# Tokens sorted by expert on TensorE before they are scattered, expert units in plain fp32, and linear attention on row halves

## The chip, the cores and the metric

The kernel runs on one core of a Trainium2 chip. The metric is the device time of one execution in microseconds, the median of three runs. A core has five engines that run side by side and wait for each other through semaphores: PE (TensorE: matmuls), DVE (VectorE), ACT (ScalarE), POOL (GpSimd) and SP (SyncE, which here only issues transfers). Below, "up" and "down" name the matmuls of an expert, and a "part" is one half of the tokens.

## The reference, cut to what matters

8192 tokens of 64 channels go through a convolutional position code, a conv attention, an attention pooling, then a mixture of experts, a linear attention and a second mixture. The last three are what the change touches:

```python
def _L2_ffn_ref(x, gate_w, gate_b, w1, w2, w3):      # _L3_ffn_ref is the same with other weights
    logits = jnp.einsum('bsd,de->bse', x, gate_w) + gate_b
    probs = jax.nn.softmax(logits, axis=-1)
    top_probs, top_idx = jax.lax.top_k(probs, 2)      # 2 of 16 experts for each token
    top_probs = top_probs / jnp.sum(top_probs, axis=-1, keepdims=True)
    ...
    hidden = jax.nn.silu(h1) * h2                     # h1 = x w1[e], h2 = x w2[e]: 64 -> 128
    expert_out = jnp.einsum('bseh,eho->bseo', hidden, w3)   # 128 -> 64
    return jnp.einsum('bseo,bse->bso', expert_out, dispatch)

def _L3_attn_ref(x, qkv_w, qkv_b, lunchbox, proj_w, proj_b):
    h = x @ qkv_w + qkv_b                             # 8 heads of 64: q, v
    ...
    attn = jnp.einsum('bhdn,dr->bhrd', q, lunchbox) * scale
    res = jnp.einsum('bhrd,bhdn->bhnd', attn, v)      # a gain for each channel of v
    out = res.reshape(Bsz, Nseq, Hh * D) @ proj_w + proj_b
...
t = t + _L2_ffn_ref(_ln_t(t), ...)
t = t + _L3_attn_ref(_ln_t(t), ...)
t = t + _L3_ffn_ref(_ln_t(t), ...)
```

All inputs and outputs are float32.

## The kernel before, in words

The tokens lie in SBUF as 64 tiles of 128. Two halves ("parts") of 32 tiles each go through a mixture one after the other. The program is a row of stages, each a block in which every engine has its own instruction list, with a barrier between blocks: norm, attention and pooling up to about 212 us; the first mixture (`stage_mixture`, `first=0`) to about 683; the linear attention (`stage_linear`) to about 1025; the second mixture (`first=1`) to about 1374; the output (`stage_out`).

**Routing** of a part (`route_tensor`, `route_scalar`, `route_vector`): norm; a split of each token into a high part in fp32r (TensorE's reduced fp32 format) and the low rest (L1134, L1224), kept side by side as 128 values in `HL`; transposes (L1055) and logits by fp32r matmuls (L1061); DVE finds the two best experts (L1239 to L1255); PE ranks the tokens within each expert with two matmuls (L1071); from the rank DVE works out a slot for each of a token's two copies (L1264 to L1282) and the owner of each block of 256 slots (L1286 to L1288).

**Scatter** (L1029, POOL): for each of the two copies and each tile one indirect DMA writes 128 rows of 512 bytes (high and low part) to the slots in `blocks_x` in HBM: 64 issues a part. **Gather** (L1041, POOL): 64 indirect DMAs a part bring 128 rows of 256 bytes back from `blocks_y`.

**Units**: a unit is two blocks of 256 slots, 24 units a part. SP reads the owners of the unit into registers and fetches the weights of the two experts from `WR` (L1016). ACT loads the unit's tokens (L1156), rounds the weights (L1151), moves the transposed tokens out of PSUM (L1162), applies Silu (L1167), rounds the product (L1173) and stores the result (L1177). DVE makes the low half of the weights (L1298), the product (L1305), its low half (L1311), and adds the two halves of the result (L1321). PE transposes four tiles (L1082), then does 8 up-matmuls of 256 columns (L1098) and 8 down-matmuls (L1109), each on a high or a low half.

In the first mixture the instruction lists run in the order route part 0, route part 1, units part 0, units part 1; POOL's in the order scatter 0, scatter 1, gather 0. The linear stage starts with gather 1 of the first mixture and ends beside scatter 0 of the second: its parts are `tokens(0)`, values of part 0, routing of part 0 of the next mixture (with the last combining and the norm of part 1 in between), values of part 1. In the second mixture route part 1 comes first, then scatter 1 and the units.

**Linear attention**: for each of 8 steps `k` (4 a part) and 8 heads, one plain fp32 matmul of 512 columns with block-diagonal weights `wv` gives the values (L1521); DVE adds the bias and multiplies by the gain (L1646); ACT makes the high half (L1586) and DVE the low one (L1655); the projection is 16 fp32r matmuls a step (L1534); ACT adds the bias (L1594), PE turns the result (L1547) and DVE adds it to the residual (L1664).

Combining (L1358, L1359 of `combine_quarter`) weighs the gathered rows and adds them to X. The queue lists above are written by hand; no planner orders them.

## Time and profile before

| | us |
|---|---|
| median of three runs (1460.9, 1464.16, 1465.24) | 1464.16 |
| the profiled execution | 1469.28 |
| its span, first to last instruction | 1467.4 |
| PE busy | 637.6 (43%) |
| DVE busy | 698.1 (48%) |
| ACT busy | 406.1 (28%) |
| POOL busy | 572.5 (39%) |

The profile is one execution. Its mean granted TensorE clock was 0.671 of full speed. A row of the timeline tells when an instruction started, how long it took, its engine and line, output and input with their shapes, and in brackets how long the engine had been idle and what released it. "remote" is a semaphore that no visible instruction of the trace explains at that time; "issue" is time in which the engine waited for nothing that the profile shows. A plain fp32 matmul leaves two records, an fp32r matmul and a transpose one.

### The profile page before, as it was taken

How to read it: one execution, taken by the hardware profiler on the slowest of the kernel's cores; microseconds unless marked ns; L12 is line 12 of the kernel's file. 1: busy time of each engine (PE TensorE's matmuls, PEld its weight loads, DVE VectorE, ACT ScalarE, POOL GpSimd, SP SyncE). 2: the span in 40 equal slices, each digit the busy share in tenths (PEclk: the TensorE clock that was granted, in tenths of full speed). 3: DMA queues.
4: the chain of work that ended last, by engine and by line, in shares of the span. 5: the costliest groups of instructions: out<-in, count | busy, mean ns of one | idle time of the engine just before them, and what ended most of it. 6: DMA issues, size and time to landing. Idle time of an engine off the chain costs nothing. (4 is left out here: it accounts for less than half of the span.)

```text
span 1467.4 us, 12320 instructions
## 1 busy us (share of the span) xinstructions
PE 637.6 (43%) x3397; PEld 508.0 (35%) x3397; DVE 698.1 (48%) x1125; ACT 406.1 (28%) x688; POOL 572.5 (39%) x559
## 2 busy tenths in 40 slices
PE   4977603201313940393528545247431393228400
PEld 3967503101313840382213242123321282128300
DVE  6567396404303920399316696135640392029611
ACT  2442422201203820283103231012320282028300
POOL 0424150771772057302770006720067305730375
PEclk9989655555655965596658757568565596559655
DMA  3039100211323741284210001100122284128311
GB/s 84 5 52 365 19 0 1 86 52 41 95 72 109 231 134 42 82 252 90 52 25 1 0 1 41 52 21 1 56 97 72 95 251 135 42 62 253 98 39 35
DMA packets 126200, 118.91 MB, mean 81 GB/s; under 512 B 24918, under 2 KB 111526, under 8 KB 126148
## 3 DMA queue, kind: packets, MB, share of 16 engines
q1 hardware_dynamic: 56104, 54.93, 12.3%
q10 hardware_dynamic: 53659, 38.16, 9.0%
q0 software_dynamic: 16384, 25.20, 6.0%
q8 instruction: 23, 0.38, 0.1%
q14 instruction: 30, 0.24, 0.1%
HBM read 42.73 MB, written 44.04 MB: 59 GB/s over the span
## 5 line engine op out<-in xcount | busy, mean ns | idle before, releaser
L1029 POOL DMA_INDIRECT blocks_x<-L_ffnmhl,L_ffnslot x192 | 191.7, 999 | 238.2 <-DVE L_ffnslot L1282 180.7
L1098 PE MATMUL L_ffnps<-L_ffnxt,L_ffnwr 128*128 128x256 f32 x768 | 129.3, 318 | 175.6 <-issue 149.7
L1041 POOL DMA_INDIRECT gy_last<-blocks_y,L_ffnslot x128 | 127.9, 1000 | 194.2 <-POOLq L1756 155.8
L1041 POOL DMA_INDIRECT L_ffngy<-blocks_y,L_ffnslot x128 | 122.6, 958 | 175.5 <-DMA blocks_y<-L_ffnyb 137.1
L1098 PEld LDWEIGHTS L_ffnps<-L_ffnxt,L_ffnwr 128*128 128x128 f32 x768 | 111.3, 215 | 180.5 <-issue 154.2
L1305 DVE TENSOR_TENSOR L_ffnhid<-L_ffngate,L_ffnps 128x512 f32<-128x512 f32 x96 | 65.5, 684 | 217.7 <-remote 135.4
L1109 PE MATMUL L_ffnps<-L_ffnwr,L_ffnhh 128*128 128x128 f32 x384 | 97.7, 287 | 121.0 <-DVE L_ffnhlo L1311 94.8
L1151 ACT CAST L_ffnwr<-L_ffnwb 128x640 fp32r<-128x640 f32 x96 | 69.8, 728 | 208.8 <-remote 85.3
L1109 PEld LDWEIGHTS L_ffnps<-L_ffnwr,L_ffnhh 128*128 128x128 f32 x384 | 80.6, 210 | 126.2 <-issue 125.8
L1521 PE MATMUL l_ps<-l_xT,l_wv 128*128 128x512 f32 x128 | 88.1, 785 | 79.2 <-issue 50.1
L1321 DVE TENSOR_REDUCE L_ffnyb<-L_ffnps 128x256 f32<-128x512 f32 x96 | 65.8, 685 | 112.5 <-remote 56.4
L1029 POOL DMA_INDIRECT blocks_x<-L_ffnlhl,L_ffnslot x64 | 63.6, 994 | 136.0 <-DVE L_ffnslot L1282 116.8
L1646 DVE SCALAR_TENSOR_TENSOR l_vg<-l_ps,lw_bv,l_gain 128x512 f32<-128x512 f32 x64 | 48.0, 750 | 136.3 <-remote 60.5
L1109 PE MATMUL L_ffnps<-L_ffnwr,L_ffnhlo 128*128 128x128 f32 x384 | 100.5, 295 | 0.0
L1586 ACT CAST l_vh<-l_vg 128x512 fp32r<-128x512 f32 x64 | 39.6, 619 | 194.5 <-DVE l_vg L1646 112.5
L1082 PE MATMUL L_ffnps<-ident,L_ffnxb 128*128 128x128 f32 x384 | 71.2, 319 | 47.2 <-DMA L_ffnxb<-blocks_x 28.0
L1162 ACT CAST L_ffnxt<-L_ffnps 128x512 fp32r<-128x512 f32 x96 | 56.1, 584 | 127.0 <-remote 88.6
L1298 DVE TENSOR_TENSOR L_ffnwr<-L_ffnwb,L_ffnwr 128x640 fp32r<-128x640 f32 x96 | 78.2, 818 | 13.5 <-ACT L_ffnwr L1151 8.7
L1055 PE MATMUL L_ffnps<-ident,L_ffnmhl 128*128 128x128 f32 x96 | 22.4, 421 | 136.1 <-issue 70.3
L1109 PEld LDWEIGHTS L_ffnps<-L_ffnwr,L_ffnhlo 128*128 128x128 f32 x384 | 81.2, 211 | 0.0
L1167 ACT ACTIVATE L_ffngate<-L_ffnps 128x512 f32<-128x512 f32 x96 | 57.5, 601 | 58.2 <-remote 38.2
L1082 PEld LDWEIGHTS L_ffnps<-ident,L_ffnxb 128*128 128x128 f32 x384 | 48.1, 160 | 56.2 <-issue 26.6
(293 smaller groups left out, 1395.5 us busy)
## 6 DMA issues: line engine op xcount, KB each, us to landing
L_ffnwb<-WR SPq DMA_DIRECT2D x192, 160.0 KB
L_ffnxb<-blocks_x ACTq DMA_DIRECT2D x96, 256.0 KB
blocks_x<-zeros SPq DMA_DIRECT2D x2, 6144.0 KB, 29.4
blocks_y<-L_ffnyb ACTq DMA_DIRECT2D x96, 128.0 KB, 2.1
WR<-in_L_ffn_w SPq DMA_DIRECT2D x10, 512.0 KB
blocks_x<-L_ffnmhl,L_ffnslot POOLq DMA_INDIRECT x192
Xc<-in_x SPq DMA_DIRECT2D x4, 512.0 KB, 8.3
L_ffngy<-blocks_y,L_ffnslot POOLq DMA_INDIRECT x128
```

The lines of the kernel that those rows point to most:

```text
L1029: pool.indirect_dma_start(self.XD[part], bass.IndirectOffsetOnAxis(self.slot[:, part, k, t:t + 1], 0), self.HL[part][:, t].rearrange("p a ...
L1041: pool.indirect_dma_start(self.GY[part][:, k, t], None, self.YD[part], bass.IndirectOffsetOnAxis(self.slot[:, part, k, t:t + 1], 0)).then_ ...
L1082: ins = pe.transpose(ps[:, j % 2, s * P:(s + 1) * P], self.xb[:, j % 4, s], K["ident"][:])
L1098: ins = pe.matmul(ps[:, bank + j % 2, slots], self.wr[:, j % 4, k, b, c0:c0 + HID], x[:, slots], start=(k == 0), stop=(k == 1))
L1109: ins = pe.matmul(o, h[:, j % 2, s * P:(s + 1) * P], self.wr[:, j % 4, :, s * P // BS, 2 * HID:WC], start=(k == 0), stop=(k == 1))
L1151: act.copy(self.wr[:, j % 4, 0], self.wb[:, j % 4]).then_inc(self.w_hi, 1)
L1162: act.copy(self.xt[:, j % 2], ps[:, j % 2, :]).then_inc(self.xt_out, 1)
L1167: act.activation(self.gate[:, j % 2], ps[:, 2 + j % 2, :], ACT.Silu).then_inc(self.silu, 1)
L1298: dve.tensor_tensor(self.wr[:, j % 4, 1], self.wb[:, j % 4], self.wr[:, j % 4, 0].bitcast(F32), ALU.subtract).then_inc(self.w_lo, 1)
L1305: dve.tensor_tensor(self.hid[:, j % 2], self.gate[:, j % 2], ps[:, 4 + j % 2, :], ALU.mult).then_inc(self.prod, 1)
L1321: dve.tensor_reduce(self.yb[:, j % 4].rearrange("p (s c) -> p s c", c=C), y, AX.X, ALU.add).then_inc(self.y_out, 1)
L1521: pe.matmul(ps[:, n % 2, :], wv[:, h].rearrange("p a c -> p (a c)"), xT[:, BC * (k % KP):BC * (k % KP + 1)].rearrange("p b n -> p (b n)"), ...
```

## The change

Within a part, the tokens of each tile are first put in the order of their experts, by a matmul with a one-hot matrix, and only then written to HBM, in groups of four slots of one expert.

- **Sort** (`sort_scalar`, `sort_vector`, `sort_tensor`): a tile's 256 copies go to 304 places, 76 groups of 4 (each expert's share is rounded up to a multiple of 4). ACT takes the distance of each place to the middle of a token's two places, DVE compares it with half their difference, and PE multiplies: 4 matmuls a tile with 76 weight columns and 64 moving columns. ACT copies two tiles out of PSUM into `xs`, which has room for 8. POOL issues one indirect DMA a tile, 76 rows of 1 KB: 32 issues a part. Gathers stay as they are.
- **Routing**: no split into halves; 16 transposes and 32 logit matmuls on row halves a part in plain fp32; `place_vector` works out each tile's places and the HBM row of each group; `slot_vector` the slots for the gather. A part's blocks need 27 units in place of 24.
- **Units**: in plain fp32. No weight transfers: ACT copies both up weights of the unit's first block from `WR` in SBUF (128x256), DVE those of the second block; the down weights are read in place. The owners are read into registers on PE, ACT and DVE. PE does 2 transposes, 8 up-matmuls on 64 rows and 128 columns (two halves of the tokens on two row halves), 4 down-matmuls of 64 columns. DVE does the product and a copy of the result. Loads and stores of a unit are issued by SP. The 54 units of a mixture are one stream, written out with no loop.
- **Order**: the routing of part 1 is issued in small steps between the units of part 0 (`weave`). In the linear stage PE does the whole sort of part 0 of the second mixture before the values of part 1.
- **Linear attention**: values by matmuls on 64 rows for two heads at once (two a value step), the projection as 8 plain fp32 matmuls a step; no high and low halves.

The core of the diff (the routing arithmetic, buffers and semaphore names are left out):

```diff
     def scatter(self, pool, part):
-        for k in range(2):
-            pool.wait_ge(self.slotted, 2 * part + k + 1)
-            for t in range(TH):
-                pool.indirect_dma_start(self.XD[part], bass.IndirectOffsetOnAxis(self.slot[:, part, k, t:t + 1], 0),
-                                        self.HL[part][:, t].rearrange("p a c -> p (a c)"), None
-                                        ).then_inc(self.scattered[part], 16)
+        pool.wait_ge(self.placed, part + 1)
+        for i in range(TH):
+            t = part * TH + i
+            pool.wait_ge(self.xs_out, t // 2 + 1)
+            pool.indirect_dma_start(self.XD[part], bass.IndirectOffsetOnAxis(self.place[0:SBT, part, i:i + 1], 0),
+                                    self.xs[:, t % NX], None).then_inc(self.scattered[t % NX], 16)
...
+    def sort_tensor(self, pe, part):
+        pe.wait_ge(self.placed, part + 1)
+        for t in range(part * TH, (part + 1) * TH):
+            pe.wait_ge(self.hot_out, t + 1)
+            if t % 2 == 0 and t % TH >= 4:
+                pe.wait_ge(self.xs_out, t // 2 - 1)
+            for s in range(SB):
+                c0 = t % 2 * SB * C + s * C
+                ins = pe.matmul(self.ps[0:SBT, self.sort_bank(t), c0:c0 + C], self.hot[:, t % NH, s * SBT:(s + 1) * SBT],
+                                self.XN[part][:, t % TH], start=True, stop=True)
+            ins.then_inc(self.sorted, 1)
...
+    def sort_scalar(self, act, part, lag):
+        def rows(pair):
+            act.wait_ge(self.sorted, 2 * pair + 2)
+            for t in (2 * pair, 2 * pair + 1):
+                if t >= NX:
+                    act.wait_ge(self.scattered[t % NX], 16 * (t // NX))
+            act.copy(self.xs[:, 2 * pair % NX:2 * pair % NX + 2].rearrange("p t c -> p (t c)"),
+                     self.ps[0:SBT, self.sort_bank(2 * pair), :]).then_inc(self.xs_out, 1)
...
+    def sort_vector(self, dve, part):
+        for t in range(part * TH, (part + 1) * TH):
+            dve.wait_ge(self.apart, t + 1)
+            if t >= NH:
+                dve.wait_ge(self.sorted, t - NH + 1)
+            dve.tensor_scalar(self.hot[:, t % NH], self.ab[:, t % NH], self.mid[:, part, 1, t % TH:t % TH + 1], None,
+                              ALU.is_equal).then_inc(self.hot_out, 1)
...
+    def experts(self, eng, engine, n, b0, b1):
+        owners = self.owner[0:1, n // NU, n % NU * UNIT + b0:n % NU * UNIT + b1]
+        _, found = self.nc.values_load_multi_w_load_instructions(owners, engines=[engine], min_val=0, max_val=E - 1)
...
+        def up(n):
+            for b in range(UNIT):
+                for w in range(2):
+                    for half in range(2):
+                        rows = slice(half * C, (half + 1) * C)
+                        ins = pe.matmul(ps[:, 2 + n % 2 * 2 + half, w * BS + b * P:w * BS + (b + 1) * P],
+                                        self.wr[rows, n % 3, b, w * HID:(w + 1) * HID],
+                                        self.xc[rows, n % 2, :, b * BSB:(b + 1) * BSB], start=True, stop=True)
...
+        for n in range(PARTS * NU + 4):
+            if n < PARTS * NU:
+                load(n)
+            if n >= 4:
+                store(n - 4)
...
             def _(pe):
-                for part in range(first, PARTS):
-                    mix.route_tensor(pe, part)
-                mix.tensor(pe)
+                    run(mix.turn_tensor(pe, 0))
+                    run(mix.rank_tensor(pe, 0))
+                    weave(mix.sort_tensor(pe, 0), mix.turn_tensor(pe, 1), [19, 20, 21, 22, 27, 28, 29, 30])
+                    side = chain(mix.rank_tensor(pe, 1), mix.sort_tensor(pe, 1))
+                    at = [5] + spread(14, 11, TH)
+                units = mix.tensor(pe)
+                weave(units, side, at, NU - 3)
...
+                def value(k, h):
+                    for par in range(2):
+                        rows = slice(par * C, (par + 1) * C)
+                        pe.matmul(ps[:, n % 2 * 2 + par, :], wraw[rows, 1, h].rearrange("p a c -> p (a c)"),
+                                  xT[rows, BC * (k % KP):BC * (k % KP + 1)].rearrange("p b n -> p (b n)"),
+                                  start=True, stop=True).then_inc(v_mm, 1)
```

## Rows read from the trace of the kernel before

**Rows 1.** page, the span in 40 equal slices: busy tenths of POOL

```profile
POOL 0424150771772057302770006720067305730375
```

**Rows 2.** windows of 25 us: busy us (instructions) of each engine, granted clock, DMA share

```profile
400.00:425.00 25.00, 2.08 (x8) 1.78 (x8) 1.52 (x2) 2.41 (x4) 19.00 (x20) 0.50 0.22 69
...
475.00:500.00 25.00, 22.78 (x179) 22.07 (x179) 22.16 (x35) 19.50 (x36) 0.00 (x0) 0.93 0.81 241
...
525.00:550.00 25.00, 10.32 (x51) 9.66 (x51) 4.38 (x6) 4.77 (x9) 18.92 (x20) 0.57 0.34 99
...
775.00:800.00 25.00, 22.03 (x52) 9.84 (x52) 18.82 (x30) 10.27 (x19) 0.00 (x0) 0.91 0.00 1
...
925.00:950.00 25.00, 5.96 (x8) 2.35 (x8) 2.70 (x4) 2.08 (x4) 19.20 (x20) 0.57 0.13 52
```

**Rows 3.** timeline around the last issue of the second scatter

```profile
451.08 0.97 POOL L1029 DMA_INDIRECT blocks_x<-L_ffnmhl,L_ffnslot  x1 [0.30 <-issue]
...
460.52 0.59 ACT L1162 CAST L_ffnxt<-L_ffnps 128x512 fp32r<-128x512 f32 x1 [3.47 <-remote]
...
460.53 1.13 SPq L1016 DMA_DIRECT2D L_ffnwb<-WR  x2
```

**Rows 4.** timeline of first mixture: start, us, engine, line, operation, [idle before <-releaser]

```profile
412.88 0.59 ACT L1162 CAST L_ffnxt<-L_ffnps 128x512 fp32r<-128x512 f32 x1 [10.60 <-remote]
...
413.52 2.08 PE L1098 MATMUL L_ffnps<-L_ffnxt,L_ffnwr 128*128 128x256 f32 x8 [24.64 <-issue]
...
423.37 0.60 ACT L1167 ACTIVATE L_ffngate<-L_ffnps 128x512 f32<-128x512 f32 x1 [9.90 <-remote]
```

**Rows 5.** waits in 265 to 350: us in total, times, longest

```profile
DVE L_ffnmlg L1239 <- PE L_ffnps L1061: 77.0, 1, 77.0
```

**Rows 6.** timeline of POOL: first issues of its runs, and one beside a DVE copy

```profile
255.66 1.19 POOL L1029 DMA_INDIRECT blocks_x<-L_ffnmhl,L_ffnslot  x1 [47.27 <-DVE L_ffnslot L1282]
...
522.16 0.98 POOL L1041 DMA_INDIRECT L_ffngy<-blocks_y,L_ffnslot  x1 [70.11 <-DMA blocks_y<-L_ffnyb]
...
684.66 0.95 POOL L1041 DMA_INDIRECT gy_last<-blocks_y,L_ffnslot  x1 [82.07 <-POOLq L1756]
...
694.47 1.18 POOL L1041 DMA_INDIRECT gy_last<-blocks_y,L_ffnslot  x1 [0.31 <-issue]
...
885.01 1.68 POOL L1029 DMA_INDIRECT blocks_x<-L_ffnlhl,L_ffnslot  x1 [116.80 <-DVE L_ffnslot L1282]
...
1221.13 0.98 POOL L1041 DMA_INDIRECT L_ffngy<-blocks_y,L_ffnslot  x1 [67.02 <-DMA blocks_y<-L_ffnyb]
...
1375.42 0.95 POOL L1041 DMA_INDIRECT gy_last<-blocks_y,L_ffnslot  x1 [73.73 <-POOLq L1756]
```

**Rows 7.** timeline of a free unit stream, DVE and PE

```profile
483.33 0.81 DVE L1298 TENSOR_TENSOR L_ffnwr<-L_ffnwb,L_ffnwr 128x640 fp32r<-128x640 f32 x1
...
485.86 0.81 DVE L1298 TENSOR_TENSOR L_ffnwr<-L_ffnwb,L_ffnwr 128x640 fp32r<-128x640 f32 x1
...
486.30 0.27 PE L1109 MATMUL L_ffnps<-L_ffnwr,L_ffnhh 128*128 128x128 f32 x1
...
486.52 0.28 PE L1109 MATMUL L_ffnps<-L_ffnwr,L_ffnhh 128*128 128x128 f32 x1
```

**Rows 8.** groups of instructions: count, busy us, mean ns of one, idle before

```profile
L1029 POOL DMA_INDIRECT blocks_x<-L_ffnmhl,L_ffnslot x192 | 191.7, 999 | 238.2 <-DVE L_ffnslot L1282 180.7 <-issue 57.5
...
L1298 DVE TENSOR_TENSOR L_ffnwr<-L_ffnwb,L_ffnwr 128x640 fp32r<-128x640 f32 x96 | 78.2, 818 | 13.5 <-ACT L_ffnwr L1151 8.7 <-issue 3.8
...
L1305 DVE TENSOR_TENSOR L_ffnhid<-L_ffngate,L_ffnps 128x512 f32<-128x512 f32 x96 | 65.5, 684 | 217.7 <-remote 135.4 <-issue 41.7 <-ACT L_ffngate L1167 35.2
```

**Rows 9.** timeline of DVE: first step after ranking

```profile
247.77 1.22 DVE L1264 TENSOR_TENSOR_SCAN L_ffnmcum<-reset,L_ffnps 128x512 f32<-128x512 f32 x1 [0.74 <-PE L_ffnps L1071]
```

**Rows 10.** timeline of PE in the linear stage: two value calls

```profile
784.83 1.02 PE L1521 MATMUL l_ps<-l_xT,l_wv 128*128 128x512 f32 x2
...
786.72 1.02 PE L1521 MATMUL l_ps<-l_xT,l_wv 128*128 128x512 f32 x2
```

More of the change, by code:

```diff
@@ L10 @@
 from contextlib import ExitStack
+from itertools import chain
 import numpy as np
@@ L886, with run, weave, spread @@
 UNIT = 2
-NU = -(-(2 * TH * P // BS + E - 1) // UNIT)
+BSB = P // UNIT
+BS = BSB * SB
+NU = -(-((TH * SBT + E * (BSB - 1)) // BSB) // UNIT)
 NBLK = NU * UNIT
+NSB = NBLK * BSB
+NX = 8
+NH = 8
 WC = 2 * HID + C
+ROUND = 1.5 * 2.0 ** 23
+I32 = mybir.dt.int32
+def run(steps):
+    for _ in steps:
+        pass
+def weave(main, side, at, until=None):
+    done = 0
+    for n, _ in enumerate(main):
+        while done < len(at) and at[done] <= n:
+            next(side, None)
+            done += 1
+        if n == until:
+            return
+def spread(first, steps, count):
+    return [first + i * steps // count for i in range(count)]
 class Mixture:
@@ new lines, in turn_tensor, with rank_tensor @@
+        pe.wait_ge(self.tr_ev, 4 * part + 4)
+        for i in range(TH):
+            half = slice(i % 2 * C, (i % 2 + 1) * C)
+            ins = pe.matmul(ps[:, 6 + i % 2, i // 2 * E:(i // 2 + 1) * E],
+                            self.XT[half, i // 8, i // 2 % 4 * P:(i // 2 % 4 + 1) * P], self.gw[half], start=True, stop=True)
+            if i == TH - 1:
+                ins.then_inc(self.lg_mm, 1)
+            if i % 8 == 7:
+                yield
+    def rank_tensor(self, pe, part):
+        ps, K = self.ps, self.K
@@ new lines, in down @@
+        def down(n, found):
+            if n >= 1:
+                pe.wait_ge(self.y_out, n)
+            pe.wait_ge(self.prod, n + 1)
+            for b in range(UNIT):
+                for half in range(2):
+                    c0 = (2 * b + half) * C
+                    ins = pe.matmul(ps[:, 1, c0:c0 + C], self.hid[:, n % 2, b, half],
+                                    self.WR[:, bass.ds(found[b], 1), 2 * HID:WC], start=True, stop=True)
+            ins.then_inc(self.down, 1)
+        last = PARTS * NU
@@ new lines, in tensor, with norm_scalar @@
+        found = {}
+        for n in range(-2, last):
+            if n + 2 < last:
+                found[n + 2] = self.experts(pe, mybir.EngineType.PE, n + 2, 0, UNIT)
+                turn(n + 2)
+            if 0 <= n + 1 < last:
+                up(n + 1)
+            if n >= 0:
+                down(n, found.pop(n))
+                yield
+    def norm_scalar(self, act, part):
+        for g in (2 * part, 2 * part + 1):
+            self.ln.square(act, g)
+            yield
+        for g in (2 * part, 2 * part + 1):
+            self.ln.root(act, g)
+            yield
@@ new lines, in sort_scalar @@
+    def sort_scalar(self, act, part, lag):
[6 more added lines that the diff above has]
+                     self.ps[0:SBT, self.sort_bank(2 * pair), :]).then_inc(self.xs_out, 1)
+        act.wait_ge(self.chosen, part + 1)
+        for t in range(part * TH, (part + 1) * TH):
+            if t >= NH:
+                act.wait_ge(self.hot_out, t - NH + 1)
+            act.activation(self.ab[:, t % NH], self.K["slots"][:], ACT.Abs, bias=self.mid[:, part, 0, t % TH:t % TH + 1]
+                           ).then_inc(self.apart, 1)
+            if t % 2 and t % TH > 2 * lag:
+                rows(t // 2 - lag)
+            yield
+        for pair in range((part + 1) * TH // 2 - lag, (part + 1) * TH // 2):
+            rows(pair)
+            yield
@@ new lines, in silu @@
+        def silu(n):
+            act.wait_ge(self.up, n + 1)
+            if n >= 2:
+                act.wait_ge(self.prod, n - 1)
+            bank = 2 + n % 2 * 2
+            act.activation(self.gate[:, n % 2], ps[:, bank:bank + 2, 0:BS], ACT.Silu).then_inc(self.silu, 1)
+        last = PARTS * NU
+        for n in range(-2, last):
+            if n + 2 < last:
+                tokens(n + 2)
+                self.stage(act, mybir.EngineType.Activation, act.copy, n + 2, 0, UNIT // 2, self.w_act)
+            if 0 <= n + 1 < last:
+                silu(n + 1)
+            if n >= 0:
+                yield
@@ new lines, in prepare, with norm_vector, choose_vector @@
+    def prepare(self, dve, then):
+        dve.memset(self.delta[:, :, 0:1], 0.0)
+        then(dve.tensor_copy(self.delta[:, :, E + 1], self.K["dump"][:]))
+    def norm_vector(self, dve, then, part):
+        ln = self.ln
+        groups = (2 * part, 2 * part + 1)
+        for step in (ln.sum, lambda dve, then, g: ln.center(dve, g), ln.variance, ln.normalize):
+            for g in groups:
+                step(dve, then, g)
+                yield
+    def choose_vector(self, dve, then, part):
+        ps, K = self.ps, self.K
@@ L1344, in combine, with weights @@
+        def weights(n):
+            self.stage(dve, mybir.EngineType.DVE, dve.tensor_copy, n, UNIT // 2, UNIT, self.w_dve)
+        last = PARTS * NU
+        for n in range(2):
+            weights(n)
+        product(0)
+        for n in range(last):
+            if n + 2 < last:
+                weights(n + 2)
+            if n + 1 < last:
+                product(n + 1)
+            result(n)
+            yield
     def combine(self, dve, then, part):
```

802 lines of the change are left out of this document (382 added, 420 removed).

## The prediction

> **What bounds the kernel now.** I read the tenths of the page first. The profiled run took 1469.28 us with a span of 1467.4, 5 us over the median of 1464.16; all sums below are made against 1469. No engine is busy for half of the span, so no total says what a change is worth. The POOL row of it shows, from slice 7 on, eight solid runs with gaps between them [rows 1]. Then I read the windows. In a stretch without POOL work a unit stream has PE 22.78 and DVE 22.16 us busy of 25 at a granted clock of 0.93; beside POOL's issues, 400:425 has PE 2.08 and DVE 1.52 us at 0.50, and the linear stage has PE 5.96 in 925:950 against 22.03 in 775:800 [rows 2]. POOL itself stays at a constant 0.97 us an issue plus 0.30 between two [rows 3].
>
> What stands still there is the timeline's to say. PE starts its eight up-matmuls at 413.52 and is busy 2.08 us; ScalarE, which waits for them, starts only at 423.37, after 9.90 us "remote" [rows 4]. So a result of PE that another engine waits for is released about 8 us late while POOL issues, and each hand-over from PE in a unit or a head pays it. It lasts beyond the last issue: 451.08 + 0.97 to 460.52, some 8.5 us [rows 3]. The waits show the largest case: routing of part 1 lost 77.0 us at its logits behind the scatter of part 0 [rows 5]. The kernel is therefore a row of POOL runs of 64 x 1.27 = 81 us with little beside them, and free stretches that PE or DVE bounds. Each main step begins or ends at a first POOL issue, and these cut the span into pieces [rows 6].
>
> **The change piece by piece.** First the three prices.
>
> *A unit.* Now it comes every 485.86 - 483.33 = 2.53 us, and DVE's four steps fill that [rows 7]. The change takes away the weight subtraction (0.818) and the subtraction of the product (0.68, as the product), and replaces the reduction by a plain copy. It adds a 128x256 weight copy, so DVE falls to about 1.4 [rows 8]. PE goes from 20 records to 26: 2 transposes, 8 up-calls and 4 down-calls in plain fp32, two records to a call. At 0.11 us a record (the low halves at 486.30 and 486.52 stand two records apart, 0.22) that is 2.9 us [rows 7]. The owner's expert number is now read into registers on PE, ScalarE and DVE, where SP did it before. That read has no row. It costs PE nothing if its queued matmuls cover it, and at most 1.4 us, since SP did one and two weight issues (1.13 us together) inside 2.53 [rows 3, 7]; I take 0.5, nearer to nothing because PE's array has work queued. A unit is then 3.4 us, bound by PE (2.9 to 4.3). There are 27 per part in place of 24, as groups of four tokens of one expert are padded. SP's 192 weight transfers vanish and ScalarE's loads and stores move to SP; a load waits there behind the store of four units earlier, which the spare buffers cover, and without that cover each unit would pay about one store.
>
> *A sort with its scatter.* POOL issues 32 times per part, not 64: 32 x 1.27 = 41 us. No row has an issue of 76 rows of 1 KB. The nearest is one of 128 rows of 512 B (0.999) [rows 8]; the bounds are 0.6 (by rows moved) and 1.2 (by bytes), and I keep 0.97 plus 0.30. Each tile now needs PE (8 records, 0.9 us warm, 1.7 at the low clock), ScalarE and DVE before POOL may issue, and eight row buffers let these run ahead. I add one late release of 8.5: 50 us per sort in the open (30 to 110).
>
> *Placing.* After ranking, DVE now has 21 operations of 128x512 and 8 small ones ahead of the first scatter, where 255.66 - 247.77 = 8 us sufficed [rows 6, 9]. At 0.69 each, with two scans of 1.22 and the strided ones dearer, they come to about 18.5. That is +11. Dropping the high and low halves of the tokens gives back about 3.
>
> The pieces then are [rows 6]:
> 1. Up to the first scatter, 255.7 us: +11 placing, +5 as the slots come ahead of the sort, +4 for the first pair of tiles through four engines, -3 for the halves: **+17**.
> 2. First scatter to first gather, 266.5 us (two scatters of 81, routing of part 1 crawling behind the first, most units behind the second). Now a sort of 50, then 27 x 3.4 = 92 of units, into which PE's sorting of part 1 (20) is woven, and 15 for late releases beside that scatter's 41 us. DVE has 112 us there (27 x 2.4 for units with the register read at its upper end, 15 x 0.69 for choosing, 18.5 placing, 5 slots, 32 x 0.4 for the one-hot tiles), which hides under PE's 127. With 3 to drain: 180, so **-86**.
> 3. Gather 0 to the linear stage's gather, 162.5 us. The gathers are untouched, 81 us. Today's first 25 us beside it still hold 51 records, 2.5 units, while the stream refills [rows 2]; the new stream runs on without refilling, so I count five (two to six), then 9 to recover, 22 x 3.4 = 75 and 14 for combining: 179, **+16**.
> 4. Linear stage up to the scatter for the second mixture, 200.3 us. DVE loses the low halves (0.68) and ScalarE the high ones, but DVE does not bound this in the open: PE is busy 22.03 of 25 [rows 2], and one head takes 786.72 - 784.83 = 1.89 us [rows 10]. Its records stay: a call of 512 columns in plain fp32 has two records where fp32r has one but needs a high and a low pass. So values and projections stay near 15 us a step (12 to 16); half as many hand-overs in the late state, less preparation and no halves give 16 back against placing's 11: **-5**.
> 5. That scatter to gather 0 of the second mixture, 336.1 us. Today: values under a scatter, routing of part 1 in the open, a second scatter, units. Now PE finishes the sort before part 1's values: 50, then 9 for slots and gains, 32 heads x 1.89 + 13 = 73, then units with the whole routing of part 1 woven in, 132: 264, **-72**.
> 6. Gather 0 to the last gather, 154.3 us: 81 + 9 + 75 + 4 = 169, **+15**.
> 7. The last gather in the open, from 1375.4: unchanged, **0**.
>
> Sum: 17 - 86 + 16 - 5 - 72 + 15 = -115, so about **1354 us**. What is late next is PE in the units.
>
> **Where rules of the Trainium skill bear on it.** Today's matmuls use all 128 rows, or fewer without a partner in the other half, so no row shows two of 64 rows at once; my 16 up-records run one after the other. The Trainium skill, "TensorE: Matmul & The Clock Gate", Part 3, says that matmuls in separate row groups run concurrently; that rule gives the first rival below. Against the change: DVE's copies of weights and its comparisons lie beside POOL's issues. Under a DVE copy of 64x512 an issue went from 0.97 to 1.18 us [rows 3, 6], 0.2 more, and I count nothing for it. The Trainium skill, "SBUF — State Buffer", "Who interferes with whom", has such copies shut GpSimd out for a whole instruction; the trace agrees in sign, with 0.2 us. The same section says that PE never waits on anyone: true of its own busy time here, not of those who wait for it.
>
> **The rivals.**
> *Halves at once.* The two 64-row up-calls go to different rows and banks. If they overlap, a unit loses 8 x 0.11 = 0.9 us on (27 + 22) x 2 unhidden units, 88 us, and the value calls 8 x 3.5 = 28: about **1238**. For it: nothing between the pair waits. Against: no row shows it. 0.20.
> *PE and POOL in lockstep (slower).* POOL's issue now waits for ScalarE's copy, which waits for PE, whose results are the ones released late [rows 4]. If the late state returns after every four tiles, a sort takes 8 x (4 x 1.27 + 8.5) = 109 in place of 50: 4 x 59 = 236 more, **1590**. It turns the sign once a sort costs 29 more than my 50. Against: a starved POOL lets the state drain within 8.5 us, and one drain per sort is in the sum already. 0.12.
> *Units at the low clock (slower).* At 0.50 a record takes 0.21: 26 of them 5.5, a unit 6.0. 98 units x 2.6 = 255, **1609**; if half of them, about 1482. For it: 0.50 beside POOL. Against: 0.93 in a dense unit stream [rows 2]. 0.07.
> *The weaving does not hide.* The change says that part 1's routing goes between units; if units stop for its whole scatter as now, each mixture loses 41 + 9 in place of 15: +70, **1424**. 0.10.
> *DVE holds POOL.* 0.2 us on 128 issues, and on the gathers beside copies as much: +35 at the most, **1389**. 0.06.
>
> **How the numbers follow.** My forecast gets 0.45. Its own bounds, a unit of 2.9 to 4.3 and a sort of 30 to 110, reach from about 1290 to beyond 1450, since 98 units carry the first. Faster by over 0.3% (what a measurement of this kernel can tell from no change): nearly all of the forecast, 0.43, with 0.20, 0.10 and 0.05: 0.78. Slower: lockstep and low clock, less what lies at their mild end: 0.17. Between: 0.05. The range goes from halves at once, 1230, to half the units at the low clock, 1480; it leaves out the lockstep and the worse half of the clock, some 0.18 with the odd faster case.
>
> **What would show it.** Right: POOL's scatter lines halve in count and a sort spans near 50 us; units come 3.4 us apart with PE dense at a clock near 1; DVE's 77.0 wait at the logits is gone; the pieces between first issues read 273, 180, 179, 195, 264, 169. Wrong: 64-row calls starting in pairs; POOL waiting for ScalarE's copies for most of a sort; a unit over 4.8 us; units standing still beside part 1's scatter; values that take longer than 1.89 a head.

## The result, and the profile after

The changed kernel took 1446.7 us (median of ten runs, 1429.34 to 1454.43) beside 1465.7 for the kernel before: ratio 0.9845, 95% interval 0.9808 to 0.9882. That is faster, by 19 us where 115 were forecast. The profiled execution took 1451.65 us, 5 over the median, with a span of 1449.8.

The first thing to read is again POOL's timeline, the first issue of each run, which answers to [rows 6]:

```profile
274.51 1.32 POOL L1047 DMA_INDIRECT blocks_x<-L_ffnmxs,L_ffnplace  x1 [68.16 <-issue]
...
325.03 1.13 POOL L1047 DMA_INDIRECT blocks_x<-L_ffnmxs,L_ffnplace  x1 [0.30 <-issue]
...
405.78 1.13 POOL L1047 DMA_INDIRECT blocks_x<-L_ffnmxs,L_ffnplace  x1 [79.62 <-ACT L_ffnmxs L1215]
...
489.44 0.99 POOL L1058 DMA_INDIRECT L_ffngy<-blocks_y,L_ffnslot  x1 [16.41 <-DMA blocks_y<-L_ffnyb]
...
666.03 0.94 POOL L1058 DMA_INDIRECT gy_last<-blocks_y,L_ffnslot  x1 [96.93 <-POOLq L1877]
...
890.21 1.17 POOL L1047 DMA_INDIRECT blocks_x<-L_ffnlxs,L_ffnplace  x1 [143.30 <-ACT L_ffnlxs L1215]
...
1207.93 0.98 POOL L1058 DMA_INDIRECT L_ffngy<-blocks_y,L_ffnslot  x1 [16.42 <-DMA blocks_y<-L_ffnyb]
...
1358.10 1.26 POOL L1058 DMA_INDIRECT gy_last<-blocks_y,L_ffnslot  x1 [70.45 <-POOLq L1877]
```

Differences of these starts give the pieces of the prediction:

| piece | before | forecast | after | off by |
|---|---|---|---|---|
| 1 up to the first scatter | 255.7 | 273 | 274.5 | +2 |
| 2 to gather 0 | 266.5 | 180 | 214.9 | **+35** |
| 3 to the linear stage's gather | 162.5 | 179 | 176.6 | -2 |
| 4 to the second mixture's scatter | 200.3 | 195 | 224.2 | **+29** |
| 5 to its gather 0 | 336.1 | 264 | 317.7 | **+54** |
| 6 to the last gather | 154.3 | 169 | 150.2 | -19 |
| 7 to the end | 92.0 | 92 | 91.7 | 0 |

The routing and the sort came as costed: the first sort runs from 274.51 to 325.03 + 1.13, 51.7 us for 50. Its split was another one. An issue of 76 rows of 1 KB takes 1.13 and 0.30 follow, so 32 of them are 46 us, and waits for ScalarE's copies, the longest of 3.1 us, add the rest; I had 41 and 8.5. The misses lie where units are woven with routing (2 and 5) and where the linear attention runs (4, and the first half of 5).

Windows of the changed kernel, cut by stage (columns as in [rows 2]): units with arithmetic of part 1 in between, units with its sort, a free stream after gather 0 at the low and at the high clock, and the free stream of the second mixture:

```profile
327.00:396.00 69.00, 54.03 (x379) 45.90 (x379) 43.49 (x85) 26.05 (x53) 0.00 (x0) 0.65 0.19 59
396.00:489.50 93.50, 72.30 (x626) 64.92 (x624) 34.03 (x91) 40.33 (x88) 36.80 (x33) 0.74 0.24 69
574.00:618.00 44.00, 40.32 (x226) 34.25 (x226) 13.10 (x29) 12.66 (x28) 0.00 (x0) 0.50 0.18 54
622.00:651.00 29.00, 28.19 (x308) 24.72 (x304) 15.55 (x36) 15.26 (x34) 0.00 (x0) 1.00 0.32 97
1300.00:1352.00 52.00, 51.87 (x548) 45.31 (x547) 27.64 (x63) 27.87 (x61) 0.00 (x0) 0.97 0.33 103
```

And two units of each of the two free streams in PE's timeline, by their up-matmuls (L1155; L1168 are the down-matmuls):

```profile
587.95 2.08 PE L1155 MATMUL L_ffnps<-L_ffnxc,L_ffnwr 64*128 64x128 f32 x16
...
589.96 1.97 PE L1168 MATMUL L_ffnps<-WR,L_ffnhid 128*128 x8
...
592.28 2.08 PE L1155 MATMUL L_ffnps<-L_ffnxc,L_ffnwr 64*128 64x128 f32 x16
...
636.07 1.16 PE L1155 MATMUL L_ffnps<-L_ffnxc,L_ffnwr 64*128 64x128 f32 x16
...
638.42 1.16 PE L1155 MATMUL L_ffnps<-L_ffnxc,L_ffnwr 64*128 64x128 f32 x16
```

A free unit is 592.28 - 587.95 = 4.33 us at a granted clock of 0.50 (1.2 GHz) and 638.42 - 636.07 = 2.35 at 1.00 (2.4 GHz). Neither is the 3.4 of the forecast, which used 0.11 us a record and 0.5 for the register read. In the first mixture the stream stayed at the low clock for 44 us with PE busy 40.32 of them; in the second it was at 0.97 nearly from its start. In the two woven stretches the granted clock was 0.65 and 0.74.

In the linear stage, PE's timeline in a free stretch, which answers to [rows 10] (L1668 are the values, L1679 the projection, L1692 the turning of the result):

```profile
969.02 1.13 PE L1668 MATMUL l_ps<-l_xT,lw_wraw 64*128 64x512 f32 x4
970.08 2.04 PE L1679 MATMUL l_ps<-l_vg,l_pwb 128*128 128x512 f32 x2
971.95 0.35 PE L1692 MATMUL l_ps<-l_twin,l_oT 128*128 128x64 f32 x2
...
974.23 1.13 PE L1668 MATMUL l_ps<-l_xT,lw_wraw 64*128 64x512 f32 x4
```

A pair of value calls (four records, two row halves) takes 970.08 - 969.02 = 1.06 us, but one projection call (two records) 971.95 - 970.08 = 1.87. Two heads come every 974.23 - 969.02 = 5.21 us, where they took 3.78 before [rows 10].

### The profile page after: what moved, and what is told of

It reads as the page before. It is cut to its first block and busy times, and to the rows that moved or that the text cites. A ratio compares the mean times of both kernels' runs of the same rounds, so it can differ in the third digit from the quotient of the medians.

```text
span 1449.8 us, 16615 instructions
## 1 busy us (share of the span) xinstructions
PE 856.5 (59%) x5421; PEld 650.9 (45%) x5421; DVE 622.4 (43%) x1194; ACT 371.2 (26%) x735; POOL 459.1 (32%) x430
## 5 line engine op out<-in xcount | busy, mean ns | idle before, releaser
L1047 POOL DMA_INDIRECT blocks_x<-L_ffnmxs,L_ffnplace x96 | 109.6, 1142 | 409.9 <-ACT L_ffnmxs L1215 319.7
L1155 PE MATMUL L_ffnps<-L_ffnxc,L_ffnwr 64*128 64x128 f32 x1728 | 187.3, 361 | 77.5 <-issue 49.9
L1168 PE MATMUL L_ffnps<-WR,L_ffnhid 128*128 x864 | 157.6, 341 | 82.1 <-DVE L_ffnyb L1442 51.7
L1155 PEld LDWEIGHTS L_ffnps<-L_ffnxc,L_ffnwr 64*128 64x128 f32 x1728 | 157.0, 256 | 106.9 <-issue 101.9
L1168 PEld LDWEIGHTS L_ffnps<-WR,L_ffnhid 128*128 128x128 f32 x864 | 140.6, 247 | 103.3 <-issue 97.0
L1679 PE MATMUL l_ps<-l_vg,l_pwb 128*128 128x512 f32 x128 | 127.8, 1099 | 9.4 <-DVE l_vg L1782 9.4
L1108 PE MATMUL L_ffnps<-L_ffnmxm,L_ffnmhot 128*76 128x64 f32 x768 | 86.3, 283 | 49.4 <-DVE L_ffnmhot L1376 31.3
L1108 PEld LDWEIGHTS L_ffnps<-L_ffnmxm,L_ffnmhot 128*76 128x76 f32 x768 | 79.6, 196 | 55.2 <-issue 39.6
L1442 DVE COPY L_ffnyb<-L_ffnps 128x256 f32<-128x256 f32 x108 | 45.3, 420 | 60.7 <-remote 22.7
L1668 PE MATMUL l_ps<-l_xT,lw_wraw 64*128 64x512 f32 x128 | 43.5, 770 | 34.0 <-DVE l_vg L1782 34.0
L1835 PE MATMUL o_ps<-ident,X 128*128 128x128 f32 x32 | 8.8, 431 | 84.0 <-DVE X L1474 51.7
L1692 PEld LDWEIGHTS l_ps<-l_twin,l_oT 128*128 128x128 f32 x128 | 26.9, 239 | 68.8 <-issue 60.3
## 6 DMA issues: line engine op xcount, KB each, us to landing
blocks_x<-zeros SPq DMA_DIRECT2D x2, 3456.0 KB, 20.8
```

The source lines that it names most:

```text
L1047: pool.indirect_dma_start(self.XD[part], bass.IndirectOffsetOnAxis(self.place[0:SBT, part, i:i + 1], 0), self.xs[:, t % NX], None).then_in ...
L1108: ins = pe.matmul(self.ps[0:SBT, self.sort_bank(t), c0:c0 + C], self.hot[:, t % NH, s * SBT:(s + 1) * SBT], self.XN[part][:, t % TH], star ...
L1155: ins = pe.matmul(ps[:, 2 + n % 2 * 2 + half, w * BS + b * P:w * BS + (b + 1) * P], self.wr[rows, n % 3, b, w * HID:(w + 1) * HID], self.x ...
L1168: ins = pe.matmul(ps[:, 1, c0:c0 + C], self.hid[:, n % 2, b, half], self.WR[:, bass.ds(found[b], 1), 2 * HID:WC], start=True, stop=True)
L1442: dve.tensor_copy(self.yb[:, n % 4], ps[:, 1, 0:SB * C]).then_inc(self.y_out, 1)
L1668: pe.matmul(ps[:, n % 2 * 2 + par, :], wraw[rows, 1, h].rearrange("p a c -> p (a c)"), xT[rows, BC * (k % KP):BC * (k % KP + 1)].rearrange ...
```

## The experiments

All ratios are to the kernel before, timed beside it; the changed kernel's is 0.9845.

**The projection's columns.** Two kernels alter only the order in which ScalarE stores the transposed tokens, so that the projection reads runs of 32 values in place of every fourth: the changed kernel, whose edit is shown without its semaphores, and the kernel before.

```diff
-  act.copy(xT[:, 4 * (k % KP):4 * (k % KP) + 4].rearrange("p b n -> p (b n)"), ps[:, k % 2, :])
+  act.copy(xT[:, 4 * (k % KP):4 * (k % KP) + 4].rearrange("p b (j m) -> p b j m", j=4),
+           ps[:, k % 2, :].rearrange("p (b m j) -> p b j m", b=4, j=4))
...
-  vg[:, k % 2, par].rearrange("p h n -> p (h n)")[:, jj:HP * BC * P:4]
+  vg[:, k % 2, par].rearrange("p h (b j m) -> p (h b) j m", b=BC, j=4)[:, :, jj]
```

> The changed kernel with one thing altered: ScalarE stores the transposed tokens of the linear stage with every fourth column together, so the projection's moving operand lies in runs of 32 values instead of every fourth value. Same number of matmuls, same result. Theory (the 16-byte step of the moving operand doubles a plain fp32 call, 1.87 us where a value call of as many columns took 0.86 before the change): a projection call falls to about 0.9 us, a step k from 21 to 13.5 us, eight steps lose 60 us on PE, and with part 0 partly beside the gather some 45 to 60 us leave the total: near 1390 to 1400 us. Rival (a call with 128 rows and accumulation costs 1.87 us however its columns lie): no change, 1447 us.

> The kernel before the change, with only the order of the transposed tokens altered so that its projection, too, reads runs of 32 values instead of every fourth. Theory (the 16-byte step doubles a matmul's time in either format): an fp32r record falls from 0.45 to about 0.23 us, a head on PE from 1.89 to 1.45 us, and DVE's 1.64 us a head becomes the bound: 0.25 x 64 = 16 us at the most, 8 to 16 with the heads beside POOL's issues: ratio 0.99. Rival (only plain fp32 pays for the step): ratio 1.00.

Measured: 0.948 (0.9423 to 0.9537), 1382.8 us, for the changed kernel, and 0.9878 (0.982 to 0.9936) for the kernel before. PE's timeline of the first:

```profile
915.02 1.13 PE L1668 MATMUL l_ps<-l_xT,lw_wraw 64*128 64x512 f32 x4
916.08 1.13 PE L1679 MATMUL l_ps<-l_vg,l_pwb 128*128 128x512 f32 x2
917.04 0.33 PE L1692 MATMUL l_ps<-l_twin,l_oT 128*128 128x64 f32 x2
...
918.39 1.13 PE L1668 MATMUL l_ps<-l_xT,lw_wraw 64*128 64x512 f32 x4
```

and of the second:

```profile
779.24 1.02 PE L1521 MATMUL l_ps<-l_xT,l_wv 128*128 128x512 f32 x2
779.70 0.80 PE L1534 MATMUL l_ps<-l_vh,l_pw 128*128 128x512 f32 x1
780.34 0.40 PE L1534 MATMUL l_ps<-l_vl,l_pw 128*128 128x512 f32 x1
...
780.68 1.02 PE L1521 MATMUL l_ps<-l_xT,l_wv 128*128 128x512 f32 x2
```

A projection call falls from 1.87 to 917.04 - 916.08 = 0.96 us, two heads from 5.21 to 3.37. In the kernel before a head falls from 1.89 to 780.68 - 779.24 = 1.44. So the step of 16 bytes in the moving operand (the one that streams through TensorE) doubled the plain fp32 call, and fp32r paid for it too: a plain fp32 record (1.87 - 0.96) / 2 = 0.45 us, an fp32r record (1.89 - 1.44) / 2 = 0.22. It was worth 0.9845 - 0.948 = 0.0365 of 1466, some 53 us (10 either way by the intervals), to the changed kernel, and 18 us to the one before, where at most 16 were expected. Both theories held, the second a little beyond its figure.

**Nothing woven.** Part 1's routing and sort are issued whole ahead of part 0's units on PE, ScalarE and DVE (PE's edit is shown), first in the changed kernel, then with the contiguous projection as well:

```diff
+                run(side)
                 units = mix.tensor(pe)
-                weave(units, side, at, NU - 3)
-                run(side)
                 run(units)
```

> The changed kernel with the routing and sorting of part 1 issued whole ahead of the units of part 0 in both mixtures, as before the change, not in steps between them. Theory (the low clock costs the units, and weaving does not cause it): choosing 10, placing 18.5, slots 5 and a sort of 50 come into the open, the sort's 32 us of PE leave the units, which stay near 4.3 us: 84 + 117 = 201 in place of 163 in the first mixture and 214 in place of 183 in the second, so plus 60 to 80 us, about 1515. Rival (the steps in between keep the clock low): units at 2.4 us after some 20 us of recovery, 84 + 85 = 169 and 181: plus 5, about 1450.

> The contiguous projection together with routing and sorting of part 1 ahead of the units. Theory (the two act in different stages and add up): the ratio to the kernel before was 0.948 with the first alone, and the second took 0.7% of the changed kernel, so 0.941 and about 1372 us. Rival (they share time, since the linear stage and the second mixture overlap in nothing else): 0.948, no gain over the contiguous projection alone.

Measured: 0.9775 (0.9728 to 0.9823), 1423.6 us, and 0.9407 (0.9371 to 0.9443), 1362.9 us. So the weaving, which was to hide some 30 us of arithmetic and a sort of 50 in each mixture, costs 0.7% instead, about 10 us. In each of the two pairs the intervals touch, but both give the same; the first kernel came out below both of its forecasts, nearer to the rival's. Windows of the second, first mixture: arithmetic of part 1, its sort, all 27 units of part 0, and units after gather 0:

```profile
326.00:356.00 30.00, 4.63 (x29) 3.98 (x30) 25.96 (x49) 6.28 (x13) 0.00 (x0) 0.50 0.07 21
356.00:404.00 48.00, 33.70 (x270) 30.47 (x269) 16.19 (x41) 22.58 (x46) 36.40 (x32) 0.57 0.21 55
404.00:470.00 66.00, 66.00 (x715) 57.97 (x714) 36.09 (x82) 37.66 (x82) 0.00 (x0) 1.00 0.35 109
564.00:616.00 52.00, 51.15 (x533) 44.87 (x532) 26.45 (x60) 26.65 (x58) 0.00 (x0) 0.96 0.34 102
```

The 27 units take 66 us, 2.44 each, at a clock of 1.00. Side by side with the changed kernel: 30 + 48 + 66 = 144 us one after the other, against 489.5 - 327 = 162.5 woven. Their stream follows the sort at once, and the clock is high from the first unit.

The pieces of the two contiguous kernels, from the first POOL issues (275.25, 483.94, 645.21, 846.46, 1133.40, 1290.17 woven; 275.85, 471.58, 630.30, 831.22, 1106.30, 1260.57 not woven), tell which miss goes with which cause:

| piece | forecast | changed | contiguous | contiguous, nothing woven |
|---|---|---|---|---|
| 2 | 180 | 214.9 | 208.7 | 195.7 |
| 3 | 179 | 176.6 | 161.3 | 158.7 |
| 4 | 195 | 224.2 | 201.3 | 200.9 |
| 5 | 264 | 317.7 | 286.9 | 275.1 |
| 6 | 169 | 150.2 | 156.8 | 154.3 |

The projection accounts for 23 of the 29 us of piece 4 and 31 of the 54 of piece 5. Piece 3 moves by 15 between the first two kernels although neither its gather nor its units were altered: the clock came up at other times after the gather (0.50 in 574 to 618 in the changed kernel).

**One half woven.** What of the weaving does harm? Two kernels with the contiguous projection: only the arithmetic between the units and the sort whole after 25 of them, and only the sort between the units. The edits take the other steps out of the lists `at`; this is DVE's in the first mixture for the first of the two:

```diff
-                    at = [0, 0, 1, 1, 2, 2, 3] + spread(6, 7, 13) + spread(13, 11, TH) + [24] * 5
+                    at = [0, 0, 1, 1, 2, 2, 3] + spread(6, 7, 13)
```

> The contiguous projection, with the choosing and placing arithmetic of part 1 still woven between the units of part 0, but its sort issued whole after 25 of these units. Theory (the woven sort is what slows the units: it makes PE wait for ScalarE and DVE in every unit, beside POOL's issues): units of 2.4 to 3.5 us while DVE's arithmetic hides, 25 x 3 = 75, sort 48 and two units, 130 from the first unit to the gather against 144 for the contiguous projection: ratio 0.93 to 0.94. Rival (any step on DVE between units is paid in full, because PE, ScalarE and DVE work on a unit in turn): units of 4.3 us at the low clock, 108 + 48 + 5 = 161, ratio 0.96 or more.

> The contiguous projection with part 1's norm, choosing and placing issued whole ahead of the units, and only its sort woven between them, at the places where the change has it. With nothing woven the ratio was 0.941, with both woven 0.948, with only the arithmetic woven 0.974. Theory (the arithmetic is what does harm, and the sort hides): the sort's gain of 0.026 comes on top of 0.941, so 0.915, about 1325 us, with units of 2.4 us up to the first woven tile. Rival (the sort between units does harm as well and only looked better behind units that were slow anyway): 0.941 to 0.96.

Measured: 0.9742 (0.9698 to 0.9786) and 0.9518 (0.9463 to 0.9574). Neither half is better than nothing woven (0.9407), so the rival held both times, and my reckoning that the gains add up fell. Windows of the second, in the first mixture: ten free units, then thirteen with the sort between them:

```profile
379.00:405.00 26.00, 25.98 (x288) 22.86 (x287) 14.69 (x36) 16.91 (x38) 0.00 (x0) 0.99 0.36 106
407.00:486.00 79.00, 57.69 (x550) 51.41 (x550) 29.23 (x77) 33.49 (x75) 34.80 (x31) 0.78 0.26 73
```

Thirteen units and 32 tiles take 79 us. One after the other they would take 13 x 2.44 + 48 = 80: in sum the sort hides nothing, with one stop of PE of 10.31 us, described below, among the 79. In the first kernel twelve units with the arithmetic in between take 53 us where 12 x 2.44 + 30 = 59 would do, but the thirteen after them, free of it, take 45 and not 32, because the clock comes up late:

```profile
339.00:392.00 53.00, 46.41 (x305) 39.95 (x305) 37.74 (x75) 18.72 (x38) 0.00 (x0) 0.60 0.19 56
392.00:437.00 45.00, 43.90 (x327) 38.22 (x325) 21.63 (x47) 18.64 (x41) 0.00 (x0) 0.66 0.23 68
```

One cost stands in every woven kernel and in no other, and no run isolates it. In the changed kernel, from the last issue of scatter 1 on:

```profile
471.90 1.13 POOL L1047 DMA_INDIRECT blocks_x<-L_ffnmxs,L_ffnplace  x1 [0.30 <-issue]
...
475.34 0.32 SPq L1026 DMA_DIRECT2D L_ffnxb<-blocks_x  x1
...
477.45 0.66 PE L1141 MATMUL L_ffnps<-ident,L_ffnxb 128*128 128x128 f32 x2 [11.59 <-DMA L_ffnxb<-blocks_x]
```

PE turns tokens two units ahead, and SP issues loads four units ahead of its stores. So the first unit of part 1 stands in both lists ahead of the last units of part 0, and its tokens come from scatter 1, which the woven sort feeds. PE idles 11.59 us, SP's ready stores wait, and gather 0, which needs them, starts at 489.44: 16.4 us after the scatter's last issue, 473.03 (16.4 in the second mixture too; 15.9 and 16.1 in the first mixture of the two kernels with one half woven). With nothing woven all 27 units of part 0 follow the sort, and nothing waits. So 11.59 of the 18.5 us by which the woven first mixture was longer, 162.5 against 144, are PE's stop, and some 7 are what the weaving loses otherwise. A kernel with the last units of part 0 ahead of that load was not run.

**Is it the clock or the order?** One plain fp32 matmul of 256 constant columns more in every unit of the changed kernel (and, in a second kernel, with the contiguous projection and nothing woven, in twelve units of each mixture after the gather):

```diff
             pe.wait_ge(self.prod, n + 1)
+            pe.matmul(ps[:, 1, 2 * P:4 * P], K["ident"][:], K["slots"][:, 0:2 * P], start=True, stop=True)
             for b in range(UNIT):
```

> The changed kernel with one matmul more in every unit: identity times 256 constant columns in plain fp32, into columns of a PSUM bank that nobody reads (two records, 0.43 us at the high clock and 0.85 at the low one). Theory (the units are slow because PE is granted the low clock, 4.34 us a unit against 2.4 at the high one, and it is granted the low one because its small matmuls work the array too little): more array work raises the clock earlier, a unit takes about 2.9 us, and with some 70 of 108 units at the low clock today the total falls by 60 to 100 us, to about 1350 to 1390. Rival (the clock has another cause, such as POOL's issues or the waits between engines): every unit pays the filler, 38 high ones 0.43 and 70 low ones 0.85, so plus 75 us, about 1520.

> As the contiguous projection with nothing woven, and one plain fp32 matmul of 256 constant columns more in twelve units of each mixture, those that run beside and right after the gather. Theory (after the gather a unit stream begins at the low clock and, in about one of two mixtures, stays there for some ten units at 4.3 us in place of 2.4; more array work ends that early, as the filler in every unit did): minus 20 for the cold units of one mixture, plus 24 x 0.43 = 10 for the fillers: 10 us less than without, and units of 2.8 us from the third after the gather in both mixtures. Rival (the clock comes up by chance of timing): plus 10 to 20 us, cold units of 5.2 us.

Measured: 0.9963 (0.9902 to 1.0024) for the first: 17 us slower than the changed kernel, neither theory's number. The clock did respond: its mean rose from 0.688 to 0.732. A filler took 0.54 us at the high clock (392.13 to 392.67), so 108 of them are 58 us if all are paid, and some 40 of these came back. But the woven units stayed slow at the high clock: in this window up-matmuls start at 386.82, 391.04 and 395.25, 4.2 us apart, and then, with up to three tiles of the sort on PE between them, 4.5 to 6.2 apart. Below it the timeline of the first of these units:

```profile
385.00:425.00 40.00, 34.26 (x377) 30.84 (x375) 22.85 (x56) 24.41 (x54) 14.91 (x13) 1.00 0.27 80
...
386.82 1.16 PE L1155 MATMUL L_ffnps<-L_ffnxc,L_ffnwr 64*128 64x128 f32 x16 [0.57 <-ACT L_ffnxc L1238]
...
388.17 0.79 DVE L1358 SCALAR_TENSOR_TENSOR L_ffnmturn<-L_ffnmfirst,iotap,L_ffnmturn 128x544 f32<-128x544 f32 x1
...
388.51 1.41 ACT L1222 ACTIVATE L_ffnmab<-slots,L_ffnmmid 128x304 f32<-128x304 f32 x3
388.99 0.72 DVE L1361 TENSOR_REDUCE L_ffnmslotf<-L_ffnmturn 128x32 f32<-128x544 f32 x1
...
389.74 0.24 DVE L1362 TENSOR_SCALAR L_ffnplace<-L_ffnmslotf,iotap 128x32 int32<-128x32 f32 x1
389.83 0.36 ACT L1238 COPY L_ffnxc<-L_ffnps 128x256 f32<-128x256 f32 x1
...
390.49 0.29 DVE L1129 COPY L_ffnwr<-WR 128x256 f32 x1 [0.51 <-issue]
...
391.04 1.16 PE L1155 MATMUL L_ffnps<-L_ffnxc,L_ffnwr 64*128 64x128 f32 x16 [1.37 <-DVE L_ffnwr L1129]
...
395.25 1.16 PE L1155 MATMUL L_ffnps<-L_ffnxc,L_ffnwr 64*128 64x128 f32 x16 [1.36 <-ACT L_ffnwr L1129]
```

PE's up-matmuls start at 391.04, released by DVE's weight copy, which came at 390.49, behind three woven steps of DVE (388.17 to 389.98); ScalarE's copy of the tokens, at 389.83, came behind three woven steps of ScalarE (from 388.51, 1.41 us). So these two units, at the full clock, are bound by a ring: PE's transposes, ScalarE's copy, PE's up-matmuls, ScalarE's Silu, DVE's product, PE's down-matmuls, each of them at most two units ahead of the next. A step put on ScalarE or DVE between units delayed PE here. In the changed kernel such waits are not all of the loss. This is the largest sum of PE's waits in its window 327 to 396 (us in total, times, longest):

```profile
PE L_ffnps L1155 <- DVE L_ffnwr L1129: 9.2, 6, 3.4
```

PE is busy 54.03 of these 69 us at a clock of 0.65; at the full clock it would be some 54.03 x 0.65 = 35, an estimate. So order and clock both hold the woven units at 4.2 us and more, and the runs do not part their shares. The second kernel gave 0.9471 (0.9424 to 0.9519), some 9 us slower than without fillers, barely clear of the noise: in the nothing-woven kernel the clock came up within a unit or a few of the gather anyway, and the fillers brought nothing.

**Row halves in turn.** The eight up-matmuls of a unit in another order, on the contiguous and not woven kernel (0.9407):

```diff
-            for b in range(UNIT):
-                for w in range(2):
-                    for half in range(2):
+            for half in range(2):
+                for b in range(UNIT):
+                    for w in range(2):
```

> The contiguous projection with nothing woven, and only the order of a unit's eight up-matmuls altered: the four on the lower 64 rows first, then the four on the upper 64, so that neighbours share their rows. Theory (neighbours on different rows run at the same time, as the trace's starts 6 ns apart say): the pairs no longer overlap, a unit goes from 2.4 to 3.2 us at the high clock, and some 100 units of both mixtures outside the gathers cost 80 us more: about 1450. Rival (the overlap lies in the records only): no change against the same kernel with the pairs.

Measured: 1.127 (1.1243 to 1.1297), 1633.9 us, 271 us more, over three times the 80 expected. The window of the 27 units of part 0 in the first mixture, and two units of PE's timeline:

```profile
405.00:545.00 140.00, 140.00 (x681) 125.24 (x681) 37.06 (x80) 36.08 (x79) 0.00 (x0) 0.50 0.17 50
...
442.90 3.09 PE L1155 MATMUL L_ffnps<-L_ffnxc,L_ffnwr 64*128 64x128 f32 x16
445.92 1.97 PE L1168 MATMUL L_ffnps<-WR,L_ffnhid 128*128 x8
...
448.25 3.09 PE L1155 MATMUL L_ffnps<-L_ffnxc,L_ffnwr 64*128 64x128 f32 x16
```

The up-matmuls take 3.02 us in place of 2.01 at the same low clock (587.95 to 589.96 in the changed kernel), so the halves do run at the same time when neighbours differ in their rows. The rest of the loss is the clock: it is granted 0.50 throughout, with PE busy all 140 us, where the same work with paired halves had 1.00. A unit is 448.25 - 442.90 = 5.35 us.

**Arithmetic inside the sort.** In the first mixture, part 1's norm, choosing and placing are issued between the tiles of part 0's sort (contiguous projection, nothing woven into units):

```diff
-  weave(mix.sort_vector(dve, 0), mix.norm_vector(dve, then, 1), [0, 1, 2, 3, 8, 9, 15, 16])
+  weave(mix.sort_vector(dve, 0),
+        chain(mix.norm_vector(dve, then, 1), mix.choose_vector(dve, then, 1), mix.place_vector(dve, then, 1)),
+        [0, 0, 1, 1, 4, 4, 7, 7] + [17, 17, 18, 18, 19, 19, 20] + spread(22, 10, 13))
```

> The contiguous projection with nothing woven into units; in the first mixture alone the choosing and placing arithmetic of part 1 (norm included) is issued between the tiles of part 0's sort instead of after it. Theory (woven steps cost where three engines work on a unit in turn, and are free where POOL's issues bound the stretch and DVE idles): the 30 us between the two scatters of the first mixture go, DVE has 54 us of work beside a sort of 50, so 20 to 28 us less than 0.941 of the kernel before: about 0.925, 1340 us. Rival (any step on DVE delays the one-hot tiles and so the sort by its own length): the sort grows by 30 us, no gain, 0.94.

Measured: 0.9349 (0.9296 to 0.9402), beside 0.9407: the intervals overlap. In the profile both sorts with the arithmetic take 115 us, against 128 one after the other:

```profile
281.00:396.00 115.00, 76.22 (x604) 70.08 (x603) 57.84 (x123) 49.74 (x100) 74.53 (x64) 0.60 0.19 50
```
```profile
276.00:404.00 128.00, 73.65 (x595) 67.52 (x594) 61.71 (x127) 51.08 (x104) 72.93 (x64) 0.59 0.17 45
```

So both sorts end 13 us sooner after the first issue, of 30 to be hidden. But that issue comes 5 us later, at 281.13 against 275.85, as more norm steps now stand between the first tiles on DVE, and gather 0 starts at 467.85 against 471.58. By the ratios it is 0.6% of the total, which the noise allows to be nothing; the runs do not decide between the two expectations.

## Why the prediction missed

The sign, the sort and the front were right; the size was wrong: 115 us forecast, 19 measured. By its steps:

- *Late releases and the length of a gather* (pieces 3, 6, 7): as read. Gathers still take 80 us, with three to four units beside them and not the five I counted; units of 2.35 us after them gave that back, and in piece 6, where the clock came up at once, more than that.
- *Placing and the front* (piece 1) and *the sort* (50): right to 2 us; an issue of 76 rows cost 1.13, near the bound by bytes.
- *A unit*, "3.4 us, bound by PE": mis-sized. It is 2.35 at the high clock and 4.33 at the low one. The rival of the halves was the true mechanism for the unit: neighbours on different rows overlap, which shows in 1.06 us for two value calls, where one call of 128 rows and as many contiguous columns took 0.96, and in 2.01 against 3.02 for the up-matmuls. The Trainium skill ("TensorE: Matmul & The Clock Gate", Part 3) has the rule that matmuls in separate row groups run at the same time, and the traces agree. The rival's 1238 did not come, because the rest of the gain was given back elsewhere. *Units at the low clock*, given 0.07, came in part as well: 0.65 and 0.74 in the woven stretches, and 44 us at 0.50 after one gather.
- *Pieces 2 and 5*, "DVE has 112 us there ... which hides under PE's 127": this step failed. I added up each engine's work and took the largest sum. From the end of the first sort (326.16) to that of the second (473.03) 147 us passed and not 127, as a woven unit takes 4.2 us and more: at the full clock it is a ring over three engines with little lead, in which waits add, and for much of the time the clock was low. Why the clock is low there stays open: waiting is not needed for it, as PE busy for 140 of 140 us was granted 0.50 too (halves in turn).
- *Piece 2*, "With 3 to drain": 16.4, the stop behind scatter 1, and again in piece 5. The rival "the weaving does not hide" (1424) had the right place, and half the reason: units slow down from the first woven step on, and only the last of part 0 stand still for the scatter.
- *Piece 4*, "values and projections stay near 15 us a step (12 to 16)": the count of records was right and the price wrong. A step of eight heads took 4 x 5.21 = 20.8. I let every record keep the mean of the old head, (1.89 - 0.13) / 4 = 0.44 us with the transpose at 0.13; a strided plain fp32 record takes 1.87 / 2 = 0.94, a contiguous one 0.48. This one term is some 53 us, in pieces 4 and 5. The Trainium skill ("SBUF — State Buffer", "Door 1: The DMA port swizzle") says that SBUF wants at least two accesses to each line of 16 bytes for full bandwidth; a step of four fp32 values makes one, and the traces agree with that rule (1.87 against 0.96). The Trainium skill, in the same section, counts a stride of four fp32 values as free; here the measurement decides, and it was not.
- *Lockstep* did not come: POOL waits for a copy of ScalarE only now and then, and a sort in the open costs 46 to 53 us everywhere.
- *DVE's copies beside POOL's issues*: I misread a row. The issue of 1.18 us at 694.47 [rows 6] lay beside other work of DVE (a memset from 694.99 on); the one beside the copy of 64x512, at 695.95, took 1.04, still above 0.95.
- *The bounds*: a unit of 2.9 and a sort of 30 would lead to 1354 - 98 x 0.5 - 4 x 20 = 1225, not "about 1290".

With the strided projection and the weaving both taken out, the kernel took 0.9407 of the kernel before, 86 us less beside it, where the forecast had 115 less. That it beats both kernels is measured; that its 1362.9 us lie near the forecast's 1354 is chance. The kernel before was at 1448.5 in that session, and pieces 2, 4 and 5 are still 16, 6 and 11 us too long, while 3 and 6 are 20 and 15 shorter than forecast, as the units after a gather are 1 us cheaper than I had them. The routing lies in the open, not hidden.

## What to carry to other kernels

When work is slipped between the steps of a pipeline that passes from engine to engine and back, add the latencies round the ring, not the busy times of each engine: free time on an engine is no cover if the next step of the ring waits behind what is put there. Look also at what an engine's list holds behind a step that waits for the slipped work: here the last units of part 0 stood behind the first of part 1, and PE was idle for 11.59 us. Before a matmul is rewritten in another format, look at how its moving operand lies; a step of four values doubled a call here. Whether vector arithmetic is better covered beside a stretch that a DMA issuer bounds is not settled: the one attempt gained less than the noise.

## What the runs showed that was not expected

- PE can be busy for all of 140 us and be granted 0.50 throughout (halves in turn), and 1.00 with the same matmuls paired. The same unit stream started at the low clock for 44 us in one mixture and at the high one in the other, in one execution.
- A matmul of 512 columns that reads every fourth value takes twice as long: 1.87 against 0.96 us in plain fp32, and a head with two fp32r records takes 0.45 us less without the step.
